# Softmax denominators in four column quarters of the array, their inverse laid out by transfers

### What does this kernel compute?

```python
xn = layernorm(x)                                   # per core: x is 2048 x 1024
q, k, v = split(xn @ w_qkv)                         # 16 heads of 64
q, k = rotate(q), rotate(k)                         # heads with the rotary bit
scores = q @ k.T * 64**-0.5 + decay + causal        # decay: heads with the decay bit
attn = softmax(scores, axis=-1)
s = (attn @ v) @ w_o
gate = softmax(xn @ gate_w.T)                       # 8 experts
ffn = xn @ weight.T + (1/16) * sum_e gate_e * lora_V_e @ (lora_U_e @ xn)
y = x + s * silu(ffn)
```

### What was edited?

The values of two steps are made first, then the denominators of the two. A denominator step has up to four matmuls of 128 x 32 weights: query half h (256 columns) and head k go to array columns 64h + 32k, so psO columns 512 to 767 hold all of it, each sum on 32 partitions in place of 64; a half that lies wholly before the diagonal is left out. Ln, Exp and reciprocal work on a new tile dn of 256 columns (the reciprocals in two parts, not four). Six transfers per head pair (SPREAD) then copy dn into oc columns 512 to 1023, on 64 partitions for each head as before, and the multiplication waits for them; it moves from step 4 (5 for the reciprocals on VectorE) to step 6, and stays at 3 in stage 0. The inverse on ScalarE moves from step 3 to step 2 (1 in stage 0). The last head pair keeps the old form. Constants of activations are given as immediates in place of tiles.

```diff
-INV_AT = (1, 2, 3, 4)
-NORM_T = 5
+INV_AT = (1, 2)
+LAST_PAIR = 8 * NC - 1
+SPREAD = ((0, 0, 0, 32), (0, 32, 0, 64), (0, 96, 32, 32), (1, 0, 64, 32), (1, 32, 64, 64), (1, 96, 96, 32))
+def inverse_t(c):
+    return 2 if c else 1
+def normalize_t(c):
+    return 6 if c else 3
...
+    dn = sbuf("dn", [128, 256], F32)
...
-        def attend(s):
+        def values(s):
...
-            for bank in range(2):
-                if t == 0 and s > 0:
...
+            if t == 0 and s > 0:
+                tensor.wait_ge(v_oc, oc_count(NPAIR * c + p - 1))
+            for k in range(2):
+                lo = 1024 * (s % NP) + 512 * k
+                tensor.matmul(home[64 * k:64 * k + 64, pre:512], v_weights(t, p, k), P[:, lo + pre:lo + 512],
+                              start=(t == 0 or s == NSTEP - 2),
+                              stop=(t == 4 * c + 3 or s == NSTEP - 3))
+        def denominators(s):
+            c, p, t = STEPS[s]
+            m = NPAIR * c + p
+            pre = max(0, 128 * t - 512 * c)
+            if t == 0 and s > 0:
+                if reciprocal_on_dve(m - 1):
+                    tensor.wait_ge(v_oc, oc_count(m - 1) + 1)
+                else:
+                    tensor.wait_ge(a_den, m)
+            if m == LAST_PAIR:
...
+            else:
+                for h in range(2):
+                    skip = max(0, pre - 256 * h)
+                    if skip >= 256:
+                        continue
+                    for k in range(2):
+                        rows = slice(64 * h + 32 * k, 64 * h + 32 * k + 32)
+                        lo = 1024 * (s % NP) + 512 * k + 256 * h
+                        mm = tensor.matmul(psO[rows, 512 + skip:768], ones64[:, 0:32], P[:, lo + skip:lo + 256],
+                                           start=t == 0, stop=t == 4 * c + 2 * h + 1)
             mm.then_inc(pe_av, 1)
...
-            attend(s)
-            attend(s + 1)
+            values(s)
+            values(s + 1)
+            denominators(s)
+            denominators(s + 1)
...
         def log_den(m):
...
-            scalar.activation(den, psO[:, 512:1024], AF.Ln, bias=zeroc[:, 0:1], scale=1.0).then_inc(a_den, 1)
+            scalar.activation(dn[:], psO[:, 512:768], AF.Ln, bias=0.0, scale=1.0).then_inc(a_den, 1)
...
             scalar.activation(dst[:, :, pre:512], src[:, :, pre:512], AF.Exp,
-                              bias=biasc[:, 0:1], scale=0.125).then_inc(a_exp, 1)
+                              bias=-M0, scale=0.125).then_inc(a_exp, 1)
...
         def normalize(m):
             lo = (m // NPAIR) * 4096 + (m % NPAIR) * 512
-            if reciprocal_on_dve(m):
-                vector.wait_ge(v_rec, 4 * (m - (8 * NC - 9)) + 4)
-            else:
-                vector.wait_ge(a_rec, a_recs(m))
-                vector.wait_ge(v_oc, oc_count(m))
+            vector.wait_ge(v_oc, oc_count(m))
+            vector.wait_ge(d_den, 96 * (m + 1))
...
+        def spread_inverse(m):
+            if reciprocal_on_dve(m):
+                sync.wait_ge(v_rec, 2 * (m - (8 * NC - 9)) + 2)
+            else:
+                sync.wait_ge(a_rec, m + 1)
+            for h, to, at, rows in SPREAD:
+                sync.dma_start(oc[to:to + rows, 512 + 256 * h:768 + 256 * h],
+                               dn[at:at + rows, :]).then_inc(d_den, 16)
...
+            if t == inverse_t(c) + 1 and s > 3:
+                spread_inverse(NPAIR * c + p - 1)
```

More of the change, by code:

```diff
@@ L229, in reciprocal_on_dve @@
     return 8 * NC - 9 <= m < 8 * NC - 1
-def a_recs(m):
-    return m + 1 if m < 8 * NC - 9 else 8 * NC - 8
 def oc_count(m):
     return m + 1 + max(0, m - (8 * NC - 9))
-INV_AT = (1, 2, 3, 4)
-NORM_T = 5
+INV_AT = (1, 2)
[5 more added lines that the diff above has]
+    return 6 if c else 3
 def diag_before(c, p, t):
@@ L313, in build @@
     mvv = sbuf("mvv", [128, 16], F32)
-    biasc = sbuf("biasc", [128, 1], F32)
-    zeroc = sbuf("zeroc", [128, 1], F32)
     onec = sbuf("onec", [128, 1], F32)
@@ L383, in build @@
     d_part = [sem(f"d_part{k}") for k in range(4)]
+    d_den = sem("d_den")
     v_wm = sem("v_wm")
@@ L552, in attend @@
             home = psS if s >= NSTEP - 2 else psO
-            for bank in range(2):
-                if t == 0 and s > 0:
[L555 to L559, removed]
-                    else:
-                        tensor.wait_ge(a_den, last + 1)
+            if t == 0 and s > 0:
+                tensor.wait_ge(v_oc, oc_count(NPAIR * c + p - 1))
@@ new lines, in values @@
+            for k in range(2):
[13 more added lines that the diff above has]
+            if m == LAST_PAIR:
+                home = psS if s >= NSTEP - 2 else psO
@@ L562, in attend @@
                 for k in range(2):
                     lo = 1024 * (s % NP) + 512 * k
-                    mm = tensor.matmul(home[64 * k:64 * k + 64, 512 * bank + pre:512 * bank + 512],
-                                       v_weights(t, p, k) if bank == 0 else ones64[:],
-                                       P[:, lo + pre:lo + 512],
+                    mm = tensor.matmul(home[64 * k:64 * k + 64, 512 + pre:1024], ones64[:], P[:, lo + pre:lo + 512],
                                        start=(t == 0 or s == NSTEP - 2),
-                                   stop=(t == 4 * c + 3 or s == NSTEP - 3))
+                                       stop=(t == 4 * c + 3 or s == NSTEP - 3))
+            else:
[8 more added lines that the diff above has]
+                                           start=t == 0, stop=t == 4 * c + 2 * h + 1)
@@ L604, in scalar_program @@
         scalar.wait_ge(v_const, 1)
-        scalar.activation(gst[:, 3:4], onec[:], AF.Ln, bias=zeroc[:, 0:1], scale=1.0)
+        scalar.activation(gst[:, 3:4], onec[:], AF.Ln, bias=0.0, scale=1.0)
         scalar.dma_start(part[:], c_part).then_inc(d_rows, 16)
@@ L617, in inverse_deviation @@
             scalar.wait_ge(v_var, i + 1)
-            scalar.activation(mv[:, 3:4], mv[:, 2:3], AF.Ln, bias=zeroc[:, 0:1],
+            scalar.activation(mv[:, 3:4], mv[:, 2:3], AF.Ln, bias=0.0,
                               scale=1.0).then_inc(a_ln, 1)
             scalar.wait_ge(a_ln, i + 1)
-            scalar.activation(mv[:, 2:3], mv[:, 3:4], AF.Exp, bias=zeroc[:, 0:1],
+            scalar.activation(mv[:, 2:3], mv[:, 3:4], AF.Exp, bias=0.0,
                               scale=-0.5).then_inc(a_rstd, 1)
@@ L627, in scalar_program @@
                 scalar.wait_ge(d_logxi, 16)
-                scalar.activation(invxi[:], invxi[:], AF.Exp, bias=zeroc[:, 0:1],
+                scalar.activation(invxi[:], invxi[:], AF.Exp, bias=0.0,
                                   scale=-1.0).then_inc(a_invxi, 1)
@@ L635, in gate_exp @@
             scalar.wait_ge(v_gsub, j + 1)
-            scalar.activation(e, e, AF.Exp, bias=zeroc[:, 0:1], scale=1.0).then_inc(a_gexp, 1)
+            scalar.activation(e, e, AF.Exp, bias=0.0, scale=1.0).then_inc(a_gexp, 1)
         def sigmoids():
@@ L646, in sigmoids @@
                     scalar.activation(sg, ff_buf(j)[:, 512 * k:512 * k + 512], AF.Tanh,
-                                      bias=zeroc[:, 0:1], scale=1.0).then_inc(a_sig, 1)
+                                      bias=0.0, scale=1.0).then_inc(a_sig, 1)
                     nff += 1
@@ L661, in last_inverse_den @@
                 scalar.wait_ge(v_lsum, 3)
-            scalar.activation(den, src, AF.Ln, bias=zeroc[:, 0:1],
+            scalar.activation(den, src, AF.Ln, bias=0.0,
                               scale=1.0).then_inc(a_lden, 1)
             scalar.wait_ge(a_lden, half + 1)
-            scalar.activation(den, den, AF.Exp, bias=zeroc[:, 0:1], scale=-1.0).then_inc(a_last, 1)
+            scalar.activation(den, den, AF.Exp, bias=0.0, scale=-1.0).then_inc(a_last, 1)
         def log_den(m):
-            den = oc[:, 512:1024]
             scalar.wait_ge(pe_av, step_of(m // NPAIR, m % NPAIR, 4 * (m // NPAIR) + 3) + 1)
@@ L671, in log_den @@
                 scalar.wait_ge(v_norm, m)
-            scalar.activation(den, psO[:, 512:1024], AF.Ln, bias=zeroc[:, 0:1], scale=1.0).then_inc(a_den, 1)
+            scalar.activation(dn[:], psO[:, 512:768], AF.Ln, bias=0.0, scale=1.0).then_inc(a_den, 1)
         def inverse_den(m):
-            den = oc[:, 512:1024]
-            scalar.wait_ge(a_den, a_recs(m))
-            scalar.activation(den, den, AF.Exp, bias=zeroc[:, 0:1], scale=-1.0).then_inc(a_rec, 1)
+            scalar.wait_ge(a_den, m + 1)
+            scalar.activation(dn[:], dn[:], AF.Exp, bias=0.0, scale=-1.0).then_inc(a_rec, 1)
         side = sigmoids()
@@ L689, in scalar_program @@
             scalar.activation(dst[:, :, pre:512], src[:, :, pre:512], AF.Exp,
-                              bias=biasc[:, 0:1], scale=0.125).then_inc(a_exp, 1)
+                              bias=-M0, scale=0.125).then_inc(a_exp, 1)
             if t == 1 and s > 1 and not reciprocal_on_dve(NPAIR * c + p - 1):
                 log_den(NPAIR * c + p - 1)
```

(25 more changed lines are left out.)

### Where does the old version spend its time?

One profiled execution on the slowest core, in us unless ns is written; L12 is line 12 of the kernel. 1 busy time (PEld: TensorE's weight loads), 2 busy tenths in 40 slices (PEclk: granted clock), 3 DMA queues, 4 the chain that ended last, 5 costly groups with the idle time before them and its releaser, 6 DMA issues.

```text
span 615.7 us, 14727 instructions; the slowest of 8 cores (611.3 to 615.7 us)
## 1 busy us (share of the span) xinstructions
PE 555.7 (90%) x5152; PEld 262.8 (43%) x5152; DVE 338.6 (55%) x659; ACT 366.9 (60%) x460; POOL 69.0 (11%) x152
## 2 busy tenths in 40 slices
PE   0787899999999999999989999999999999998693
PEld 0443454544444444444434444444444444443241
DVE  5536878865765333333432246657574856564556
ACT  2212433346777768888868776656666766576450
POOL 1301111111112121010101010010101010101014
PEclk9988999999999999999999999999999999999998
DMA  7999722250110000025051012222222262110003
GB/s 183 164 217 183 154 70 53 52 121 2 35 20 18 18 2 2 2 35 104 2 104 39 1 37 68 76 72 72 72 71 72 72 212 100 40 37 4 2 3 137
DMA packets 27434, 42.01 MB, mean 68 GB/s; under 512 B 16722, under 2 KB 16850, under 8 KB 26852
## 3 DMA queue, kind: packets, MB, share of 16 engines
q1 hardware_dynamic: 24448, 28.84, 16.1%
q0 software_dynamic: 2016, 11.03, 10.6%
q10 hardware_dynamic: 900, 1.21, 0.7%
HBM read 40.03 MB, written 8.39 MB: 79 GB/s over the span
## 4 chain that ended last, share of the span: by engine, by line
PE 74%; DVE 10%; issue 8%; ACT 5%; DMA 2%; DVEq 1%; ACTq 0%; SPq 0%
PE psF L441 41%; PE psO L564 16%; PE psS L532 11%; ACT P L689 4%; PE psS L538 4%; PE psF L442 1%; DMA QO<-x 1%; DMA tgT<-tg 1%; DVE wv L813 1%; DVE oc L871 1%; DVE VA L763 1%; DVE stats L746 1%; DVE stats L747 1%; DVE rot L784 1%; DVE QO L913 1%
## 5 line engine op out<-in xcount | busy, mean ns | idle before, releaser
L689 ACT ACTIVATE P<-psS,biasc 128x1024 bf16<-128x1024 f32 (+1 forms) x320 | 298.7, 982 | 112.9 <-PE psS L538 57.1
L441 PE MATMUL psF<-xnT,wqk 128*64 128x512 bf16 x512 | 129.6, 395 | 3.2 <-ACT xnT L613 1.4
L442 PE MATMUL psF<-xnT,wqk 128*64 128x512 bf16 x512 | 129.9, 396 | 0.0
L532 PE MATMUL psS<-QO,KT 64*128 64x512 bf16 (+3 forms) x640 | 103.5, 350 | 17.8 <-ACT P L689 16.5
L564 PE MATMUL psO<-P,VA 128*64 128x512 bf16 (+3 forms) x636 | 111.1, 348 | 0.2
L1012 POOL TENSOR_SCALAR_AFFINE_SELECT P<-P 128x256 bf16<-128x256 bf16 x128 | 53.4, 427 | 508.1 <-ACT P L689 507.9
L564 PE MATMUL psO<-P,ones 128*64 128x512 bf16 (+3 forms) x636 | 109.1, 348 | 0.0
L441 PEld LDWEIGHTS psF<-xnT,wqk 128*64 128x64 bf16 x512 | 52.0, 113 | 64.7 <-issue 30.0
L441 PE MATMUL psF<-wqk,xnT 128*64 128x512 bf16 x256 | 65.2, 381 | 5.8 <-DVE wv L813 3.8
L532 PEld LDWEIGHTS psS<-QO,KT 64*128 64x128 bf16 x640 | 28.4, 93 | 88.7 <-issue 80.0
L442 PE MATMUL psF<-wqk,xnT 128*64 128x512 bf16 x256 | 65.5, 383 | 0.0
(11 more groups left out here) (109 smaller groups left out, 643.1 us busy)
## 6 DMA issues: line engine op xcount, KB each, us to landing
wv<-x SPq DMA_DIRECT2D x12, 512.0 KB, 3.7
y<-wv SPq DMA_DIRECT2D x24, 256.0 KB, 2.1
QO<-x SPq DMA_DIRECT2D x8, 512.0 KB, 7.5
KT<-x SPq DMA_DIRECT2D x8, 512.0 KB, 6.9
wqk<-w_qk POOLq DMA_DIRECT2D x8, 512.0 KB, 21.4
wv<-w_v POOLq DMA_DIRECT2D x2, 1024.0 KB, 24.1
wqk<-w_ffT POOLq DMA_DIRECT2D x1, 2048.0 KB, 15.0
wqk<-w_o POOLq DMA_DIRECT2D x1, 2048.0 KB, 14.7
```

Source lines behind the costliest of these rows:

```text
L441: tensor.matmul(out[0:64, :], weights[:, 0:64], moving, start=start, stop=stop)
L442: return tensor.matmul(out[64:128, :], weights[:, 64:128], moving, start=start, stop=stop)
L532: mm = tensor.matmul(psS[:, lo + pre:lo + 512], KT[rows, kt:kt + 128], QO[rows, q + pre:q + 512], start=True, stop=not decay)
L689: scalar.activation(dst[:, :, pre:512], src[:, :, pre:512], AF.Exp, bias=biasc[:, 0:1], scale=0.125).then_inc(a_exp, 1)
```

### How fast was the old version?

| | before |
|---|---|
| time, median of 3 runs | 616.89 us (616.24 to 617.92) |
| span of the profiled execution (slowest core) | 615.7 us |
| spans of the eight cores | 611.3 to 615.7 us |
| TensorE matmul busy | 555.7 us (90%), 5152 matmuls |
| VectorE busy | 338.6 us (55%) |
| ScalarE busy | 366.9 us (60%), of it 298.7 us the 320 exponentials |
| matmuls psO <- P, ones (denominators) | 636, 109.1 us busy, mean 348 ns |
| matmuls psO <- P, VA (values) | 636, 111.1 us busy, mean 348 ns |
| chain that ended last, by engine | PE 74%, DVE 10%, issue 8%, ACT 5%, DMA 2% |

### Did it help?

New time over old: 1.0577, so slower.

| | before | after |
|---|---|---|
| time, median | 616.61 us (4 runs) | 652.4 us (4 runs) |
| ratio to before | | 1.0577, 95% interval 1.0551 to 1.0602 |
| span of the profiled execution (slowest core) | 615.7 us | 652.1 us |
| VectorE's multiplications waiting for the transfers | none | 60.3 us, 13 waits |
| exponential of 1024 columns, mean | 1110 ns | 1021 ns |

A forecast was written before the change was run, and what follows sets the result against it. The prediction took TensorE to set the time from about 130 to about 550 us. Saving 24 us in the denominators and adding 15 us of switches gave 9 us less: 608 us, range 599 to 619.

The forecast's parts named there:

- Where TensorE bounds the kernel, from 130 to 550 us: From about 130 to about 550 us TensorE sets the time, so TensorE time taken out there comes off the end.
- Two windows: Profile windows in which the prediction took TensorE as busy 39.3 of 40 us in stage 1, 39.4 of 40 in stage 2.
- 24 us saved in the denominators by four quarters side by side: Denominator matmuls: 211 full pairs fall from 0.215 to 0.107 us, 22.6 us; 31 pairs of 384 columns save 1.6 us.
- The rival named, quarters that overlap only two at a time: Denominators: nothing saved, 15 us of switches remain, about 632 us; the chance given for any slower outcome was 0.22.
- 15 us lost to 152 more switches of the array's shape: One more switch, 64 to 32 columns, in each of 152 double steps, 0.10 us lost at each: 15 us added.
- The net, 9 us by the prediction: Whole kernel: 24 us saved in the denominators, 15 us added by switches, so 9 us less.
- Immediates counted as nothing: Constants of activations given as immediates were expected to change the time by nothing.
- The transfers hide, since the inverse is ready several microseconds before the multiplication: Transfers of the inverse should cost nothing, as it is ready some two double steps before the multiplication.

### Why was the prediction right about the array and wrong about the time?

The prediction was 608 us in a range of 599 to 619; the kernel took 652.4 us, against 616.6 before.

- **Where TensorE bounds the kernel, from 130 to 550 us: right in the main.** What was taken from it came off the end where nothing else stood in the way: with the transfers left out (half of the queries then keep a wrong scale, all other work stays) the kernel took 604.9 us, where the immediates alone, given to the kernel before, took 613.1. Two windows were put down to the wrong stage: 130 to 170 us still holds the end of stage 0 (to about 144 us), and 210 to 250 us is mostly stage 1 (to about 233 us). TensorE is full in both, so the sum does not change; but the stretch in which the loss arose, 87 to 134 us of the kernel before, lies almost wholly ahead of the first window.
- **24 us saved in the denominators by four quarters side by side: the mechanism held.** Eight matmuls of 128 x 32 weights and 256 columns, two steps' worth, take 0.34 us with the switch behind them, where one after the other they would need 0.86 us without it. The rival named, quarters that overlap only two at a time, did not happen: that would need 0.43 us without the switch.
- **15 us lost to 152 more switches of the array's shape: about right.** The new switch, from 64 to 32 columns, took 0.10 us in a double step of stage 3, as assumed. "Changing tiling mode (not just tile) drains the TensorE" is what the Trainium skill says in TensorEngine Tiling (Array Packing), Key Properties; the 0.10 us between the two shapes, which neighbours of one shape do not lose, agree. From the values to the scores that double step takes 0.87 us in place of 0.96, about 0.1 us less, where the prediction's terms (0.215 us saved less one switch) give 0.115. The net, 9 us by the prediction, came out at 8.2 us (613.06 less 604.91), the halved work on the inverse included.
- **Immediates counted as nothing: wrong by 3.2 us.** Given alone to the kernel before, they took it from 616.2 to 613.1 us: the exponential of 1024 columns went from 1110 to 1023 ns and TensorE's waits for exponentials from 16.5 to 13.2 us. The Trainium skill gives about 93 ns for each operand that is a pointer to a [128,1] tile (ScalarE: Activation LUTs, in What ACT_TABLE_LOAD costs); the 87 ns here agree with it.
- **The transfers hide, since the inverse is ready several microseconds before the multiplication: this is the step that failed.** The inverse was ready in time: at 89.6 us in the first of the pairs that lost, where VectorE came to the multiplication at 100.1. But the prediction counted from there, and never asked when SyncE comes to issue the transfers: it did so from 102 us on. In four head pairs of stage 0 SyncE's program has, in the same step, a transpose of x ahead of the six transfers. The transpose waits for VectorE to scale an x tile, and VectorE does that directly before the multiplication that waits for the transfers. So each time the whole way (in the first of them transpose 1.3 us, x load 0.6 us, five issues 3.1 us, the sixth transfer from issue to landing 2.6 us) lay in front of VectorE: waits of 7.6 to 8.7 us, 32.7 us in all. TensorE ran dry behind them and came back at the lower clock (0.40 to 0.43 us from start to start in place of 0.215, a granted clock of 0.50). Over these four pairs the kernel fell 39.7 us behind.

That this order is the main cause of the measured outcome is shown by exchanging the two lines, transfers ahead of the transpose, and nothing else: 652.4 became 612.96 us, 0.9947 of the kernel before (0.9930 to 0.9964).

Even then the transfers do not hide wholly: with them, in the better order, the kernel took 612.96 us, without them 604.91. VectorE still waited 23.5 us in 9 multiplications, the longest 10.0 us while a 2 MB weight load was under way: the six small transfers issued beside it all landed just behind it, the last 9.7 us after its issue in place of 1.9. That this load is what delayed them was read from two traces, of the changed kernel and of the one in the better order, and not tried by itself. So the change as a whole has three parts: about 8 us gained in the array, 3 us gained by immediates, and transfers that cost 8 us when well placed and some 47 us (652.4 less 604.9) as placed here.

### What carries over to other kernels?

When work moves to a queue that already serves others, read that queue's program from the top of the same step: what stands ahead of the new transfers, what that waits for, and whether the engine it waits for is the one that will wait for the transfers. A transfer's price on a path is its issues, its landing and the longest wait in front of it in program order, not the time since its data were ready. Give constants of activations as immediates wherever the exponentials lie near the path.

### What did the runs show of the hardware?

- Changing the array from 128 x 64 to 128 x 32 weights cost 0.10 us in a double step of the changed kernel (444.70 to 444.80 us), as much as the change from 128 x 64 to the scores' 64 x 128 in the kernel before (440.96 to 441.06 us); four quarters of 32 columns and 256 moving columns then ran side by side (eight matmuls in 0.34 us with the next change of shape, where one after the other they would need 0.86).
- A constant read from a [128,1] tile, in place of an immediate, made each activation longer by 87 ns at 1024 columns (1110 against 1023 ns) and by 92 ns for a single column (295 ns in the kernel before, 203 in the changed one).
- Waits of 8 to 9 us came with a loss longer than themselves: over four of them, 32.7 us in all, the kernel fell 39.7 us behind, with a mean granted clock of 0.83 in that stretch where it was 1.00 in the same stretch of the kernel before.
- A transfer of 32 KB from SBUF to SBUF landed in 1.9 us by the median, but took up to 11.6 us in the changed kernel, issued while a 2 MB load was under way; in the kernel with the transfers issued ahead of the transpose one took 9.7 us beside that load, with the DMA engines 81% busy.
